# The causal attention's 24 first steps of row maxima, placed in the last three blocks of the expert layer before it

## What was changed

The 24 steps of the first unit's maxima are put into the plan of the expert layer, one in each period but the first of its last three blocks. From the first of these blocks on, the ring of six banks has four, and the other two are the pair in which the scores of the maxima are made, one step after the other. The row of maxima of the first half is sent to the stacks in the same place. The causal stage begins with the two steps of the second unit.

```diff
@@ -1988,8 +1988,12 @@
     plan = [("route", 0), ("top",), ("route", 1)]
     work = [("top_piece",)] * PIECES
     early, late = ahead_of(after.begin_plan()), []
+
+    NARROW, maxima, six_banks = blocks - 3, [ahead_of(more) for more in after.first_maxima()], None
     for b in range(nb):
         for t in range(HALF * b, HALF * (b + 1)):
+            if t == NARROW:
+                six_banks, plan = plan, []
             if t:
                 plan.append(("gate_rows", t))
             for m in range(STEPS):
@@ -2001,18 +2005,26 @@
                     work = work[2:]
                 if m and (late or b):
                     plan.append(late.pop(0) if late else early.pop(0) if early else ("none",))
+                if m and t >= NARROW:
+                    plan += maxima.pop(0)
             plan += [("down", t, STEPS - 1), ("add", t)]
         late = [("stats", b), ("scale", b, 0), ("scale", b, 1)] + [
             ("turn", c) for c in range(HALF * b, HALF * (b + 1))]
     plan += late
-    plan = with_banks(plan, 6, {
+    assert not maxima
+    LEFT = {
         "route": lambda part: (router.done, part + 1),
         "gate_rows": lambda c: (row_kept, c + 1),
         "gate_in": lambda t, m: (silued, STEPS * t + m + 1),
         "factor": lambda t, m: (lifted, lifted_at(t, m, False) + (1 if m == 0 else 0)),
         "gates": lambda t, m: (lifted, lifted_at(t, m, True)),
         "turn": lambda c: (turn.kept, c + 1),
-        "next_project": after.proj.released()["project"]})
+        "next_project": after.proj.released()["project"]}
+    held = [LEFT[kind](*args) for kind, *args in six_banks if kind in LEFT][-6:]
+    plan = with_banks(six_banks, 6, LEFT) + [(("narrow",), None, None)] + with_rings(
+        plan, (4, {**LEFT, "next_send": lambda u, m: (after.heads.lo_kept, HALF * u + m + 1)}),
+        (1, {"next_max": lambda u, o, p, n, half: (after.heads.maxed, o + 1)}))
+    pair = banks[:, 4:6, :]
 
     def weights(m):
 
@@ -2050,6 +2062,8 @@
                     after.proj.split_on_sp(sp, *args)
                 elif kind == "next_fill":
                     after.fill_on_sp(sp, new, *args)
+                elif kind == "next_send":
+                    after.heads.send_on_sp(sp, *args)
 
         @block.tensor
         def _(pe):
@@ -2058,7 +2072,16 @@
                 bank = None if i is None else banks[:, i, :]
                 if left and new(*left):
                     pe.wait_ge(*left[0].at(left[1]))
-                if kind == "route":
+                if kind == "narrow":
+                    for sem, n in held:
+                        if new(sem, n):
+                            pe.wait_ge(*sem.at(n))
+                elif kind == "next_max":
+                    u, o, p, n, half = args
+                    after.heads.max_on_pe(pe, new, u, p, n, half, pair)
+                elif kind == "next_send":
+                    after.heads.send_on_pe(pe, *args, bank)
+                elif kind == "route":
                     part = PARTS[args[0]]
                     router.on_pe(pe, xc[:, part.start * P:part.stop * P], part.stop - part.start, bank)
                 elif kind == "gate_rows":
@@ -2133,6 +2156,7 @@
                         rest = remains[:, tiles, :]
                         yield
 
+            after.heads.begin_on_dve()
             later = pieces(1)
             for (kind, *args), i, left in plan:
                 bank = None if i is None else banks[:, i, :]
@@ -2177,6 +2201,12 @@
                     if new(after.loaded, after.LOADS):
                         v.wait_ge(*after.loaded.at(after.LOADS))
                     after.proj.project_on_dve(v, *args, bank)
+                elif kind == "next_max":
+                    after.heads.max_on_dve(v, new, *args, pair)
+                elif kind == "next_join":
+                    after.heads.join_on_dve(v, *args)
+                elif kind == "next_send":
+                    after.heads.send_on_dve(v, new, *args, bank)
 
         @block.scalar
         def _(a):
@@ -2219,7 +2249,7 @@
 class CausalStart:
 
 
-    LOADS = 32
+    LOADS, BEGUN = 32, 24
 
     def __init__(self, core, buffers):
         self.st = st = Stage(core, "caus0")
@@ -2230,6 +2260,10 @@
         self.heads = PairHeads(st, buffers, len(self.units), GROUP * (BANK // P + NT), causal=True)
         self.proj = Projections(st, buffers, {"q": self.w[:, 0:C], "k": self.w[:, C:2 * C]},
                                 {"q": self.bias[:, 0:1], "k": self.bias[:, 1:2]})
+
+    def first_maxima(self):
+
+        return self.heads.max_plan(0)[0:self.BEGUN]
 
     def begin_plan(self):
         return self.proj.plan(0) + [("fill", u) for u in range(PairBuffers.SLOTS)]
@@ -2287,7 +2321,7 @@
 
     m_steps = [step for u in range(len(units)) for step in maxima(u)]
     ORDER = ("e w e w m e w e w", "e e w m m e e w m m e e w m e e w")
-    plan = [("begin", 0)] + [step for more in m_steps[:26] for step in more]
+    plan = [("begin", 0)] + [step for more in m_steps[begun.BEGUN:26] for step in more]
     m_steps = m_steps[26:] + [ahead_of(more) for more in after.first_maxima()]
     t, behind, late = 0, [], []
     for u, (b, g) in enumerate(units):
@@ -2420,7 +2454,6 @@
         @block.vector
         def _(v):
             new = Fresh()
-            heads.begin_on_dve()
             after.heads.begin_on_dve()
             for (kind, *args), i, left in plan:
                 bank = None if i is None else pairs[i] if kind in IN_PAIR else singles[i]
```

## The program it belongs to

```python
router_logits = jax.nn.sigmoid(x @ gate_w + gate_b)
expert_values, expert_indices = jax.lax.top_k(router_logits, k=2)
expert_values = expert_values / jnp.sum(expert_values, axis=-1, keepdims=True)
hg = jnp.einsum('bsd,edi->bsei', x, experts_wg)
hu = jnp.einsum('bsd,edi->bsei', x, experts_wu)
all_outputs = jnp.einsum('bsei,eid->bsed', jax.nn.silu(hg) * hu, experts_wd)
selected = jnp.take_along_axis(all_outputs, expert_indices[..., None], axis=2)
x = _layernorm(x + (x + _mlp(x, shared_wg, shared_wu, shared_wd)
                    + jnp.sum(expert_values[..., None] * selected, axis=2)))
...
q, k = jnp.split(x @ W_attn + b_attn, 2, axis=-1)      # 16 heads of 8 channels
att = jnp.einsum('bhtd,bhsd->bhts', q, k) * (1.0 / np.sqrt(hs))
att = jnp.where(causal[None, None], att, -jnp.inf)
att = jax.nn.softmax(att, axis=-1)                      # needs the maximum of each row
y = jnp.einsum('bhts,bsc,hc->btc', att, x, head_weights)
x = _layernorm(x + y)
```

## Where the time went without the edit

| what | us |
|---|---|
| time, median of 3 runs (6013.05 to 6021.36) | 6019.32 |
| the profiled execution, its own time | 6014.71 |
| its span in the profile | 6012.9 |
| TensorE (PE) busy in the span | 5556.6 (92%) |
| VectorE (DVE) busy in the span | 3960.6 (66%) |
| ScalarE (ACT) busy in the span | 2749.5 (46%) |
| GpSimd (POOL) busy in the span | 1089.8 (18%) |

### Profiler output for the unedited kernel

The page is one execution under the profiler, slowest core; times in us unless marked ns, Lnnn a source line. Parts: engine busy times, 40 slices in busy tenths (PEclk is TensorE's granted clock), DMA queues, the critical chain, the costliest instruction groups (busy, mean ns, idle before and its releaser), DMA issues. The chain is left out here.

```text
span 6012.9 us, 88536 instructions
## 1 busy us (share of the span) xinstructions
PE 5556.6 (92%) x33238; PEld 2845.6 (47%) x33238; DVE 3960.6 (66%) x6791; ACT 2749.5 (46%) x4388; POOL 1089.8 (18%) x731
## 2 busy tenths in 40 slices
PE   6999998788989999989999899979999999997999
PEld 2343333345557777752222277733343433434676
DVE  6777775775577777779999523267777777773412
ACT  4656565222233333347777633334444444442333
POOL 0110100120022322311220000023434333341000
PEclk7999999788989999999999899989999999998999
DMA  3211110001111111101111100000000000001000
GB/s 86 45 30 29 30 29 11 0 0 22 35 38 25 28 30 25 33 17 36 35 36 30 33 1 1 1 23 12 15 8 15 12 12 12 12 15 36 4 4 8
DMA packets 119148, 131.42 MB, mean 22 GB/s; under 512 B 44580, under 2 KB 67924, under 8 KB 118404
## 3 DMA queue, kind: packets, MB, share of 16 engines
q1 hardware_dynamic: 118216, 125.07, 9.8%
q10 hardware_dynamic: 504, 0.69, 0.1%
HBM read 102.29 MB, written 22.07 MB: 21 GB/s over the span
## 5 line engine op out<-in xcount | busy, mean ns | idle before, releaser
L583 DVE TENSOR_REDUCE l_max_parts<-l_p 128x2 f32<-128x1024 f32 x512 | 602.4, 1219 | 188.6 <-PE l_p L559 152.7
L730 ACT ACTIVATE attn_w<-l_p 128x512 f32<-128x512 f32 x1024 | 554.7, 596 | 366.2 <-PE l_p L720 254.6
L3456 DVE TENSOR_REDUCE wide_max_parts<-wide_p 128x2 f32<-128x1024 f32 x512 | 613.8, 1219 | 133.2 <-PE wide_p L3360 120.8
L2403 PE MATMUL caus_p<-caus_x_one,big 128*128 128x129 f32 x4608 | 637.7, 285 | 0.0
L2488 ACT ACTIVATE big<-caus_p 128x512 f32<-128x512 f32 (+3 forms) x768 | 345.7, 489 | 600.9 <-PE caus_p L2389 448.6
L2403 PEld LDWEIGHTS caus_p<-caus_x_one,big 128*128 128x128 f32 x4608 | 588.4, 198 | 35.4 <-issue 2.1
L583 DVE TENSOR_REDUCE rot_max_parts<-rot_p 128x2 f32<-128x1024 f32 x488 | 574.0, 1218 | 46.7 <-PE rot_p L559 44.5
L2848 ACT ACTIVATE moe_hidden<-moe_experts,moe_b 128x512 f32<-128x512 f32 x512 | 351.0, 687 | 527.4 <-PE moe_experts L2836 527.3
L3379 PE MATMUL wide_p<-wide_q,wide_k 64*128 64x512 f32 x2048 | 529.2, 595 | 0.0
L3559 ACT ACTIVATE attn_w<-wide_p 128x1024 f32<-128x1024 f32 x342 | 350.1, 1024 | 354.6 <-PE wide_p L3379 351.0
L2858 PEld LDWEIGHTS moe_experts<-big,moe_hidden 128*128 128x128 f32 x4096 | 474.2, 192 | 50.3 <-issue 49.2
(11 more groups left out here) (540 smaller groups left out, 8314.9 us busy)
## 6 DMA issues: line engine op xcount, KB each, us to landing
pair_q_stack<-q_parts SPq DMA_DIRECT2D x576, 32.0 KB
pair_k_stack<-k_parts SPq DMA_DIRECT2D x576, 32.0 KB
wide_inverse<-inverse_rows SPq DMA_DIRECT2D x64, 256.0 KB
l_q_stack<-q_parts SPq DMA_DIRECT2D x279, 32.0 KB
l_k_stack<-k_parts SPq DMA_DIRECT2D x279, 32.0 KB
big<-in_L_ffn_W SPq DMA_DIRECT2D x32, 256.0 KB, 5.6
q_parts<-pair_parts_q SPq DMA_DIRECT2D x8, 768.0 KB, 3.6
k_parts<-pair_parts_k SPq DMA_DIRECT2D x8, 768.0 KB, 3.6
```

The costliest lines, as they stand in the source:

```text
L583: self.nc.vector.tensor_reduce(self.max_parts[:, 2 * p:2 * p + 2, n, half], pair[:, :, 0:self.width(n, half)], AX.X, ALU.max).then_inc(*se ...
L730: self.nc.scalar.activation(self.exps[t % len(self.exps)], bank, ACT.Exp).then_inc(*self.exped.up())
L2403: mm = nc.tensor.matmul(outs[o % 2][:, nq % 2 * (C + 1):(nq % 2 + 1) * (C + 1)], exps[h % 2][:, kb, nq * P:(nq + 1) * P], x_one[b % 2][:, ...
L3456: nc.vector.tensor_reduce(max_parts[:, :, n, h], side, AX.X, ALU.max).then_inc(*maxed.up())
```

## On the chip

About level: a run takes 0.36% less time than it did.

The time went from 6019.92 us (median of 6 runs, 6013.05 to 6024.34) to 5997.72 us (6 runs, 5992.55 to 6000.95): a ratio of 0.9964, 95% interval 0.9951 to 0.9977, so 0.23% to 0.49% faster. The profiled execution has a span of 5994.5 us, against 6012.9 before.

What follows compares the result with a forecast made beforehand. TensorE was taken to bound the experts and VectorE the causal stage's opening. The terms summed as 6019.3 - 27.9 + 1 + 6.5 + 2, so 6001 us, within 5992 to 6011.

Steps and rivals of the forecast that it cites:

- The opening gives back 27.85 us, less 1 us for what it hid: Causal stage's opening: taking out the 24 steps, VectorE busy 27.02 us, gives back 27.85 us; 1 us allowed for hidden work.
- In the experts the added columns lengthen the stage, by about 6.5 us: Experts, TensorE busy 86.26 of 87.55 us: 24 wide steps cost at most 7.7 us, with narrower ones about 6.5.
- the reading of 0.32 us: Price of a wide step in the experts, read from its start to the next matmul's, among other work at full clock.
- Two matmuls of a step count once: Moved steps in the experts: each wide step was priced whole at 0.32 us, 24 of them at most 7.7 us.
- VectorE's added work fits, but for 2 us where the norm, the row of maxima or a block's end falls in the same period: Experts' periods: VectorE idles 1.71 us of 3.13, a step asks 1.13 on average; 2 us allowed for the collisions.
- The way in which the time was to end slower: Experts: VectorE's added 27.0 us falls wholly in TensorE's way, four banks leaving no slack; about 6026 us, chance of slower 0.04.
- Four banks in place of six cost nothing: Expert layer's ring: a bank's next writer waits for work one period old, which costs nothing.
- The slow ramp of the clock comes earlier at the same price: After the norm between the stages: clock stays low, 0.83 on average over the first 34 us; ramp comes earlier, same price.

## Afterwards

### Why the prediction was right: the opening was VectorE's alone, and in the experts TensorE pays for a step

The main cause stands in two numbers. Moving the 24 steps took 29.3 us out of the causal stage's opening (29.74 to 0.44 us) and added 10.3 us to the last three blocks of the experts (87.55 to 97.84 us). That is 19.0 us; the medians differ by 22.2 us, and the ratio's interval, 0.9951 to 0.9977 of 6019.92 us, reaches from 13.8 to 29.5 us. In a second comparison of the same kernels the medians differed by 18.0 us.

**The opening gives back 27.85 us, less 1 us for what it hid.** The mechanism was right and the size 2.4 us short. The steps had run one after the other on VectorE, busy 27.02 of 27.85 us, with TensorE at a granted 0.50 (its 1.2 GHz level). But the stretch of 27.85 us, up to 1685.73, holds only 23 of the 24 reductions. The last one came after it, a step that stays waited for that one, and the first exponential's product, at 1687.66, stood behind both:

```profile
1686.05 1.23 DVE L583 TENSOR_REDUCE caus_max_parts<-caus_p 128x2 f32<-128x1024 f32 x1
...
1687.33 0.39 PE L559 MATMUL caus_p<-pair_k_stack,pair_q_stack 32*128 32x256 bf16 x2 [1.31 <-DVE caus_max_parts L583]
```

So the opening was 29.74 us long, and 0.44 us are left of it. What the opening hid cost 0.1 us up to the first product with the weights, not 1; later costs can't be read, as the rest of the stage varies by more than that. That the gain is the steps' own time, and no effect of the stage's start, was shown by moving only some: with 12 of them moved the opening took 15.63 us, with 18 moved 8.51.

**In the experts the added columns lengthen the stage, by about 6.5 us.** The mechanism was right, the term too small: TensorE's share measured 8.84 us. The step of the prediction that was mis-sized is the reading of 0.32 us, taken in the causal stage, as the whole price of a wide step. In the experts most steps stand between two products of 128 rows, and a wide one costs 0.51 us there: its own 0.32, and 0.10 more on the product before and on the one after, whose first weight load no longer starts ahead. The narrower steps paid about as much on top (0.35 us for 128 columns). It came to 8.84 us and no more because some of the 24 steps cost less: the one in the first period of each block (0.16 to 0.32 us), the last of a block (0.09 us in the first two), and one in a period that the norm of the batch before lengthens anyway (3.97 us before, 3.99 with VectorE's part cut). Put right behind the product that spreads the gates, which has 48 rows, the same wide step cost 0.32 us and the period fell from 3.64 to 3.45 us. The Trainium skill, "TensorE: Matmul & The Clock Gate", section "Step-by-step: what each phase is for", says that the engine pulls a weight load ahead of matmuls in flight if the row groups don't conflict or the load goes to the background buffer. The trace agrees where a product of 128 rows follows another (the load began 0.11 us ahead of its matmul); behind the step, which takes 32 rows, it began with the matmul. No run tells which of the two conditions held.

**Two matmuls of a step count once.** Right: the prediction priced the two matmuls of a step as one. The two heads of a step lie in different row groups; two of 512 columns took 0.39 us together from the first's start to the end, as did a single gate product of 512 columns (0.39). By the Trainium skill, "TensorE: Matmul & The Clock Gate", section "Measured speedup vs the span model", a pack of such tiles spans one matmul and about 4 ns for each further tile; the trace agrees, with that 0.39 us.

**VectorE's added work fits, but for 2 us where the norm, the row of maxima or a block's end falls in the same period.** Right, and near in size: with the mask left out and the reductions cut to 16 columns the stretch was 1.45 us shorter, 0.75 of it the last addition. VectorE had 71.47 us of work in that stretch with the change, 30.0 more than before; without 24.9 of these the stretch lost only those 1.45 us. The way in which the time was to end slower, all of VectorE's 27 us in TensorE's way at 6026 us, is refuted by that run.

**Four banks in place of six cost nothing.** Right: with the ring narrowed and nothing moved, the stretch was 87.55 us, that of before.

**The slow ramp of the clock comes earlier at the same price.** Nothing speaks against it. The first 5.80 us after the opening became 5.92. The clock came back to full (2.4 GHz) about 9.5 us after the first exponential's product before, and about 11.4 us after it with the change; but with the ring narrowed and nothing moved, where that part of the program is the one of before, it took about 12.6 us. So the 2 us are not shown to be the change's.

The two errors of size, 2.4 us too little gain and 1.8 us too little cost, came close to cancelling, which was luck: 18.4 us were forecast, 18.9 are in the three stretches that the change touches (with the part up to the first product with the weights).

What stays open: with only 12 steps moved the two stretches were 9.3 us shorter and the median time 2.0 us (interval -9.0 to +1.8); with 18 moved they were 14.2 us shorter and the median 7.1 us (-16.2 to -5.4). Both fall short by about 7 us, and with all 24 moved nothing is missing (22.2 and 18.0 us against 19.0). So it isn't excluded that moving a part of the steps costs something set elsewhere. In their traces the rest of the causal stage took 963.39 and 961.53 us, against 958.54 before. But that part varies by itself: it took 961.95 us with the ring narrowed and nothing moved, whose program for it is that of before, and 955.75 and 959.17 in two traces of the change. What follows the causal stage has the same program in all eight traces and took from 3360.9 us (before) to 3369.0 (a trace of the change). The time that TensorE spent at its low level goes with this: in the rest of the causal stage about 89 us for the shortest (955.75) and about 114 us for the longest (964.10, with VectorE's part cut). The runs made don't tell a set cost from this spread.

### What to carry to other kernels

A stage that opens with one engine working through a list alone pays for all of it. The stage before, where that engine waits more than half of each period for another, can carry the list for what it asks of the bounding engine, here 10.3 us for 29.3. Read the price of an added matmul beside neighbours like those that it will have, and look at their rows: the same step cost 0.51 us between two products of 128 rows, and about 0.32 behind one of 48 or of 64 rows. Read the end of a stretch at the event that is to come earlier, and not at the start of the last moved step. And look at whole periods where other work of the filling engine falls in: an earlier place in the plan won about 3 us in ordinary periods and lost about 1.5 elsewhere.

### What the runs showed of the hardware

**Whether a weight load starts ahead went with the rows of its neighbour, not with the type.** These are rows of the kernel before, at full clock; `64*128` stands for 64 rows by 128 columns of the array. First a product of 64 rows (f32), which stands behind the gates' product of 48 rows (bf16, started at 1565.52), and one of 128 rows behind it; then, in the causal stage, f32 behind bf16, both of 128 rows:

```profile
1565.52 1.08 PEld L2100 LDWEIGHTS moe_p<-moe_sd,big 64*128 64x128 f32 x8
1565.74 1.05 PE L2100 MATMUL moe_p<-moe_sd,big 64*128 64x128 f32 x8
1566.72 0.30 PEld L2080 LDWEIGHTS moe_p<-x_chn,attn_w 128*128 128x128 f32 x2
1566.73 1.98 PE L2080 MATMUL moe_p<-x_chn,attn_w 128*128 128x512 f32 x4
...
1697.53 0.22 PE L2389 MATMUL caus_p<-causal_mask,ident_bf 128*128 128x128 bf16 x1
1697.53 0.97 PEld L2403 LDWEIGHTS caus_p<-caus_x_one,big 128*128 128x128 f32 x8
1697.59 1.11 PE L2403 MATMUL caus_p<-caus_x_one,big 128*128 128x129 f32 x8
```

Behind a bf16 product the load of an f32 one began 0.22 us ahead of its matmul (1565.52 to 1565.74) with 48 and 64 rows, and 0.06 us ahead (1697.53 to 1697.59) with 128 and 128. Between two f32 products of 64 and of 128 rows it began 0.01 us before the matmul (1566.72 and 1566.73). So a bf16 product doesn't hold the load back. The lead was lost where the rows changed between 128 and 64, 48 or 32; 48 and 64 counted as alike. This also fits the first period of each block, where the rows change from 64 to 128 anyway, and the step between, of 32 rows, cost nothing beyond its own time. No run changed the rows of a product and nothing else.

**The delay until the clock returned was 9.5, 11.4 and 12.6 us in three kernels.** These are the rows of 1 us in which the granted clock rose; in the microsecond before each it was 0.50. They show the kernel before, where the first exponential's product started at 1687.66, the one with the change (1667.23), and the one with the ring narrowed and nothing moved (1682.45):

```profile
1697.00:1698.00 1.00, 1.00 (x11) 0.99 (x11) 1.00 (x1) 0.21 (x1) 0.26 (x1) 0.93 0.01 2
1678.50:1679.50 1.00, 1.00 (x9) 0.87 (x9) 0.19 (x2) 0.00 (x0) 0.00 (x0) 0.94 0.84 348
1695.00:1696.00 1.00, 1.00 (x9) 0.90 (x8) 0.62 (x3) 0.68 (x2) 0.27 (x1) 0.95 0.00 0
```

With the change the loads at the start of the stage, which had run in the opening, fell into this time (DMA share up to 1.05). They don't explain the delay: in the third kernel, where they ran in the opening as before, TensorE was busy 12.01 of the 12.55 us up to 1695.00 at a granted 0.50, the longest of the three. What sets the delay stays open.
